# Projections in quarters and a later bank release in a transformer layer's attention

## The edit

The two projections of a pair of heads were computed in two halves, at steps 1 and 2 of heads 1 to 4. Now each is computed in four quarters (one for each block of 128 of the contraction), at steps 1 to 4, and its bank is listed as free again at step 6, not 4. The first projection for the next image, in head 7, was in halves at steps 2 and 3; now a quarter is at step 1, one at step 2 and two at step 3. Each waits for as many splits of x as it has blocks to read. Heads 2 and 4 compute the first scores of the next head in the order PLAIN: one a step from step 0, two in step 5. The upper and lower splits of pairs 2 and 3 stand one to three steps later, with a few unchanged.

```diff
-        PROJECT = {(0, 0): (0, 1, (0, 1)), (0, 1): (1, 1, (0,)), (0, 2): (1, 1, (1,)),
-                   (1, 1): (0, 2, (0,)), (1, 2): (0, 2, (1,)), (2, 1): (1, 2, (0,)), (2, 2): (1, 2, (1,)),
-                   (3, 1): (0, 3, (0,)), (3, 2): (0, 3, (1,)), (4, 1): (1, 3, (0,)), (4, 2): (1, 3, (1,)),
-                   (7, 2): (0, 4, (0,)), (7, 3): (0, 4, (1,)), (7, 5): (1, 4, (0,)), (7, 6): (1, 4, (1,))}
+        PROJECT = {(0, 0): (0, 1, (0, 1, 2, 3)), (0, 1): (1, 1, (0, 1)), (0, 2): (1, 1, (2, 3)),
+                   (7, 1): (0, 4, (0,)), (7, 2): (0, 4, (1,)), (7, 3): (0, 4, (2, 3)),
+                   (7, 5): (1, 4, (0, 1)), (7, 6): (1, 4, (2, 3))}
+
+        PROJECT.update({(h, t + 1): (1 - h % 2, (h + 3) // 2 if h % 2 else h // 2 + 1, (t,))
+                        for h in range(1, 5) for t in range(KC)})
         FILLING = [((), (0,)), ((), (1,)), ((2,), (3,)), ((4,), (5,)), ((), (6,)), ((), (7,)), ((), ()), ((), ())]
-        EVEN = [((), (0,)), ((1,), (2,)), ((3,), (4,)), ((), (5,)), ((), (6,)), ((), (7,)), ((), ()), ((), ())]
         ODD = [((), ()), ((0,), (1,)), ((2,), (3,)), ((), (4,)), ((), (5,)), ((), (6,)), ((), (7,)), ((), ())]
         PLAIN = [((), (0,)), ((), (1,)), ((), (2,)), ((), (3,)), ((), (4,)), ((5,), (6,)), ((), (7,)), ((), ())]
-        FIRST = [FILLING, ODD, EVEN, ODD, EVEN, PLAIN, PLAIN, [((), ())] * TILES]
+        FIRST = [FILLING, ODD, PLAIN, ODD, PLAIN, PLAIN, PLAIN, [((), ())] * TILES]
...
         UPPER = {(0, 4): (1, K_EVEN), (0, 5): (1, Q_BOTH), (0, 6): (1, K_ODD),
-                 (2, 3): (2, K_EVEN), (2, 5): (2, Q_BOTH), (2, 6): (2, K_ODD),
-                 (4, 3): (3, K_EVEN), (4, 5): (3, Q_BOTH), (4, 6): (3, K_ODD)}
+                 (2, 5): (2, K_EVEN), (2, 7): (2, Q_BOTH), (3, 0): (2, K_ODD),
+                 (4, 5): (3, K_EVEN), (4, 7): (3, Q_BOTH), (5, 0): (3, K_ODD)}
         LOWER = {(0, 5): (1, K_EVEN), (1, 1): (1, Q_BOTH), (1, 2): (1, K_ODD),
-                 (2, 4): (2, K_EVEN), (3, 1): (2, Q_BOTH), (3, 2): (2, K_ODD),
-                 (4, 4): (3, K_EVEN), (4, 7): (3, Q_BOTH), (5, 1): (3, K_ODD)}
+                 (2, 6): (2, K_EVEN), (3, 1): (2, Q_BOTH), (3, 2): (2, K_ODD),
+                 (4, 6): (3, K_EVEN), (5, 0): (3, Q_BOTH), (5, 1): (3, K_ODD)}
         UPPER_X = {(5, 1): 0, (5, 3): 1, (5, 6): 2, (6, 2): 3}
         LOWER_X = {(6, 7): 0, (7, 0): 1, (7, 1): 2, (7, 2): 3}
...
-                    elif (h, t - 2) in PROJECT and 1 in PROJECT[h, t - 2][2] and (h, t - 2) != (0, 0):
+                    elif (h, t - 2) in PROJECT and KC - 1 in PROJECT[h, t - 2][2] and (h, t - 2) != (0, 0):
                         yield "staged", 2 * PROJECT[h, t - 2][1] + PROJECT[h, t - 2][0]
...
-                            pe.wait_ge(x_split, b * KC + KC // 2 * (max(parts) + 1))
+                            pe.wait_ge(x_split, b * KC + (max(parts) + 1))
                         if 0 in parts:
                             freed(b, "J", 2 * c + i)
                         project(b + c // PAIRS, i, c % PAIRS, parts)
```

More of the change, by code:

```diff
@@ L665, in image @@
                             i, c, parts = PROJECT.get((h, t), (None, None, ()))
-                            if 1 in parts and c < PAIRS:
+                            if KC - 1 in parts and c < PAIRS:
                                 stage(b, i, c)
-                            elif 1 in parts and has_next:
+                            elif KC - 1 in parts and has_next:
                                 stage(b + 1, i, 0)
@@ L836, in project @@
                 def project(b, i, c, parts, first=False):
[L838 to L851, removed]
+                    if 0 in parts:
+                        pe.wait_ge(wqk_landed[i], b * (PAIRS * 16) + (c + 1) * 16)
+                    for k in parts:
+                        if first:
+                            pe.wait_ge(first_x_lo, k + 1)
+                        for w, xs in ((0, x_hi), (0, x_lo), (1, x_hi)):
+                            for n in range(2):
+                                mm = nc.tensor.matmul(staging(b, i, c)[:, n, 0:HALF], w_qk[:, i, w, k, :],
+                                                      xs[:, k, n * HALF:(n + 1) * HALF],
+                                                      start=(k == 0 and w == 0 and xs is x_hi),
+                                                      stop=(k == KC - 1 and w == 1))
+                    if KC - 1 in parts:
+                        mm.then_inc(qk_ready, 1)
                 def project_v(b, t):
@@ L988, in _ @@
                     nc.tensor.matmul(u_bank(j), table, onehot[:, j * CH:(j + 1) * CH], start=True, stop=True).then_inc(u_ready, 1)
-                project(0, 0, 0, (0, 1), first=True)
+                project(0, 0, 0, range(KC), first=True)
                 pe.wait_ge(u_copied, NCH)
-                project(0, 1, 0, (0, 1), first=True)
+                project(0, 1, 0, range(KC), first=True)
                 for k in range(0, KC, 2):
```

## What the kernel has to compute

```python
q, k, v = heads(x_seq @ w_q + b_q), heads(x_seq @ w_k + b_k), heads(x_seq @ w_v + b_v)
bias = (dist_bias[dist_idx] + dir_bias[dir_idx]).transpose(2, 0, 1)
scores = jnp.einsum('bhid,bhjd->bhij', q, k) / jnp.sqrt(jnp.float32(DK))
attn = jax.nn.softmax(scores + bias[None], axis=-1)
ctx = jnp.einsum('bhij,bhjd->bhid', attn, v)
attn_out = _layer_norm(ctx @ w_o + b_o + x_seq, ln1_g, ln1_b)
h = jax.nn.gelu(attn_out @ w1 + b1, approximate=False)
out = _layer_norm(h @ w2 + b2 + attn_out, ln2_g, ln2_b)
```

## The kernel as it stood

| what | before |
|---|---|
| median of 3 runs | 3488.16 us |
| profiled execution, its own time | 3489.38 us |
| span of the profile | 3487.7 us |
| PE busy | 3300.7 us (95%) |
| DVE busy | 1963.3 us (56%) |
| ACT busy | 1763.0 us (51%) |
| POOL busy | 1924.0 us (55%) |

### One profiled run, no edit

One profiled execution on the slowest core, in us unless ns is written; L12 is line 12 of the kernel. 1 busy time (PEld: TensorE's weight loads), 2 busy tenths in 40 slices (PEclk: granted clock), 3 DMA queues, 4 the chain that ended last, 5 costly groups with the idle time before them and its releaser, 6 DMA issues. The chain is left out here.

```text
span 3487.7 us, 48717 instructions
## 1 busy us (share of the span) xinstructions
PE 3300.7 (95%) x15762; PEld 2673.5 (77%) x15762; DVE 1963.3 (56%) x3030; ACT 1763.0 (51%) x2277; POOL 1924.0 (55%) x1137
## 2 busy tenths in 40 slices
PE   6899999999999999999999689999999999999998
PEld 4677767767777777677677488888888888888886
DVE  3675775766766757857667744444444444444443
ACT  2675775775756757757757543332223333322332
POOL 2685776776766857767767634344333333433331
PEclk9999999999999999999999899999999999999999
DMA  6663453544543534535445321111111111111110
GB/s 175 114 147 77 104 131 91 139 95 97 137 98 85 145 77 104 129 93 139 97 100 132 111 67 46 41 41 42 48 36 36 36 45 41 41 45 45 36 30 16
DMA packets 127786, 288.52 MB, mean 83 GB/s; under 512 B 34070, under 2 KB 57878, under 8 KB 127510
## 3 DMA queue, kind: packets, MB, share of 16 engines
q1 hardware_dynamic: 119562, 269.33, 30.7%
q10 hardware_dynamic: 8032, 16.82, 2.1%
HBM read 163.33 MB, written 36.08 MB: 57 GB/s over the span
## 5 line engine op out<-in xcount | busy, mean ns | idle before, releaser
L471 POOL TENSOR_TENSOR p_lo<-probs,p_hi 120x900 fp32r<-120x900 f32 (+1 forms) x512 | 1085.5, 2133 | 456.2 <-ACT p_hi L591 406.1
L725 DVE TENSOR_TENSOR probs<-st,bias 120x900 f32<-120x900 f32 (+1 forms) x512 | 556.3, 1091 | 268.2 <-PE st L898 218.4
L710 DVE CUSTOM_DVE_ANT_0 st<-st,bias 120x900 f32<-120x900 f32 x512 | 561.8, 1105 | 231.4 <-PE st L871 221.1
L1341 ACT ACTIVATE g<-h_ps,b_col 128x384 f32<-128x384 f32 (+1 forms) x304 | 175.7, 578 | 971.2 <-PE h_ps L1531 971.2
L1424 DVE TENSOR_TENSOR h_lo<-g,h_hi 128x384 fp32r<-128x384 f32 (+1 forms) x304 | 213.0, 701 | 755.4 <-ACT h_hi L1346 751.1
L585 ACT ACTIVATE probs<-probs 120x900 f32<-120x900 f32 (+1 forms) x512 | 486.0, 949 | 178.3 <-DVE probs L725 174.5
L591 ACT ACTIVATE p_hi<-probs 120x900 fp32r<-120x900 f32 (+1 forms) x512 | 490.7, 958 | 45.1 <-ACT probs L585 3.1
L1164 POOL TENSOR_TENSOR res<-res,g_row 128x512 f32<-128x512 f32 (+1 forms) x111 | 152.5, 1402 | 474.0 <-PE z_ps L1519 460.3
L1545 PE MATMUL y_ps<-w_hi,h_hi 128*128 128x512 f32 (+1 forms) x912 | 366.6, 402 | 3.5 <-DVE h_lo L1424 2.4
L1545 PE MATMUL y_ps<-w_hi,h_lo 128*128 128x512 f32 (+1 forms) x912 | 359.7, 394 | 0.0
L1545 PE MATMUL y_ps<-w_lo,h_hi 128*128 128x512 f32 (+1 forms) x912 | 359.0, 394 | 0.0
(11 more groups left out here) (136 smaller groups left out, 6062.5 us busy)
## 6 DMA issues: line engine op xcount, KB each, us to landing
bias<-skew SPq DMA_DIRECT2D x256, 210.9 KB, 4.7
w_qk<-qk_weights SPq DMA_DIRECT2D x60, 512.0 KB, 5.4
q_hi<-q_hi SPq DMA_DIRECT2D x128, 225.0 KB, 3.9
x_lo<-x_t SPq DMA_DIRECT2D x32, 450.0 KB, 5.5
k_hilo<-k_padded SPq DMA_DIRECT2D x64, 225.0 KB, 2.8
k_hi<-k_padded SPq DMA_DIRECT2D x64, 225.0 KB, 4.5
k_hilo<-qk_lo SPq DMA_DIRECT2D x64, 225.0 KB, 3.7
q_lom<-qk_lo SPq DMA_DIRECT2D x64, 225.0 KB, 4.3
```

Of the source, the lines that this page charges most:

```text
L471: nc.gpsimd.tensor_tensor(p_lo[0:m, s % LO_RING], probs[0:m, s % FULL_RING], p_hi[0:m, s % HI_RING].bitcast(F32), ALU.subtract).then_inc(l ...
L710: nc.vector.tensor_tensor_reduce(a, a, window(h, TILE, top), 1.0, -3e38, ALU.add, ALU.max, maxima[:, t:t + 1]).then_inc(maxed, 1)
L725: nc.vector.tensor_tensor(halves(probs[0:m, s % FULL_RING, :]), ring[HELD["S", s]][0:m, :, 0:HALF], window(h, m, top), ALU.add).then_inc(b ...
```

## On the chip

Slower: a run takes 1.5% more time than it did.

The changed kernel takes 3538.82 us, the median of 4 runs (3536.28 to 3540.85), against 3488.23 us for the kernel before in the same session: 50.6 us more, a ratio of 1.0147 with a 95% interval of 1.013 to 1.0165. The forecast was 3505 us in a range of 3488 to 3520: the direction held, the size did not. The profiled execution took 3536.28 us, with a span of 3534.6 us.

What follows compares the result with a forecast made beforehand. The prediction took TensorE to set attention's pace, so the change could only move waits. In heads 1 to 5, 16 us gained and 16 us lost cancel; head 7 loses 19 us, giving 3505 us, range 3488 to 3520.

Steps and rivals of the forecast that it cites:

- the sum for heads 1 to 5: Heads 1 to 5: 2 us per image gained and 2 us lost, 16 us each over eight images, cancelling.
- The stall in head 7: Head 7, step 1: next image's projection waits for bank 1's bias addition 4.6 us, 2.2 more than before.
- the sum of 19 us: Head 7: longer bank wait plus late last split of x, 2.7 us in each of seven images.
- the last split of x: Head 7, step 3: this split comes late for the projection by some 0.5 us.
- The bank shortage in heads 2 and 4: Step 5, two first scores on two banks: a bank is wanted after about 1.2 us, free after 1.99; 0.8 us a head.
- a wait that goes: Even heads: spreading the first scores ends one short bank wait in each, about 0.35 us.
- The small waits that the prediction added for the odd heads: Odd heads: small waits that, with 0.8 us a head from the held bank, make 2 us lost per image.
- The gain in head 3: Even-key split moves from step 4 to 6 of head 2, before head 3's longer steps; 1.41 us wait for lower probabilities.
- The rival to the forecast: Head 5's GpSimd waits go, step 5 costs nothing, heads 1 to 5 gain over 30 us: 3475 us; faster by over 0.2%: 0.1.

## Looking back

### Why the prediction was right in direction and wrong in size

**The main cause, which the prediction left out.** The 50.6 us come mainly from a wait at the start of head 5. TensorE wants q of the last pair of heads for head 6's first scores as its second job there, and the change placed ScalarE's split of that q behind the last exponentials of head 4. TensorE waits 3.67 us (3.22 us in the last image), and head 5 grows from 24.6 to 28.7 us, 35.4 us over the trace: 28.9 us are the wait, 16.6 us are more busy time of TensorE at a lower clock (a granted clock of 0.83 to 0.94 over head 5, against 1.00), and other waits gave 10.1 us back. With the split one step earlier and nothing else altered the kernel took 3494.9 us in place of 3538.8; with only the late splits of this q and of the odd keys put into the kernel before, it took 3522.5 us in place of 3489.4.

The step that failed is the sum for heads 1 to 5. The prediction set 16 us of gain against 16 us of loss there and let them cancel; measured, these heads grew by 32.2 us, 35.4 of head 5 less a small gain of the others. It followed what the moved splits mean for GpSimd (which got better) but has no term for TensorE as the reader of ScalarE's split. TensorE runs about 3 us ahead: "step 7 of head 4" on ScalarE ends after step 0 of head 5 has begun on TensorE.

The page "Trainium Architecture — The Big Picture" of the Trainium skill, section "Inside one NeuronCore", says that each engine has its own instruction stream and that the streams meet only through semaphores. The trace agrees: an instruction named for step 7 on one engine started at 965.94 us, 3.35 us after step 0 of the next head had started on the other (962.59).

**The stall in head 7, right; its sum, partly by luck.** The prediction followed the rotation of the three banks and found that the next image's projection, moved to step 1, would meet the bank that the same step's scores had just filled: a stall of 4.6 us in place of 2.4. Measured: 4.39 us in place of 2.41. The stall grew by 1.98 us, against 2.2 forecast. That the sum of 19 us met the 19.6 us of the two traces is partly luck: 13.9 us (seven times 1.98) are the longer wait, 8.0 us are more busy time of TensorE at a lower clock, which the prediction had not counted, and other waits gave 2.3 us back. With this projection alone put back, the changed kernel took 3523.6 us. A smaller term failed: 0.5 us a time for the last split of x. That split took only 1.30 us and ended at 1026.38, before TensorE came to the blocks of step 3 at 1026.76.

**The bank shortage in heads 2 and 4, right.** Holding the projection's bank through step 5 was to cost 0.8 us where two first scores fall into that step, less 0.35 us for a wait that goes. Measured: 0.45 and 0.41 us a head, 7 us in all. The changed kernel's timeline at step 5 of head 2 shows it, first scores to first scores in the same bank, 1.99 us apart:

```profile
901.74 0.58 PE L871 MATMUL st<-k_padded,q_hi 128*120 128x450 f32 x2
...
903.73 0.67 PE L871 MATMUL st<-k_padded,q_hi 128*120 128x450 f32 x2 [0.59 <-DVE maxima L711]
```

The small waits that the prediction added for the odd heads did not come. No run changed the bank's release alone, so this rests on the timeline.

**The gain in head 3, right.** The wait of 1.41 us for lower probabilities, caused by a GpSimd split in the short steps, was to go. Head 3 became 1.57 us shorter, 12.0 us in all. With only GpSimd's split of the even keys moved to step 6 of head 2 in the kernel before, head 3 fell by 1.64 us and the kernel from 3489.4 to 3482.1 us.

**Head 5's old waits.** The rival to the forecast, that head 5 would lose its waits for GpSimd and heads 1 to 5 gain over 30 us, came true in its first half: these waits (1.07, 0.28 and 1.17 us in one image) went. But the wait for ScalarE's copy of the context in the same head grew from 0.97 us to between 1.57 and 2.53 us. With the split of q one step earlier it was 2.21 to 2.29 us, and the granted clock over head 5 was 0.93 in seven of eight images, against 1.00 before. So without the wait for q head 5 is 24.1 us, only 0.4 us below before. ScalarE's split of the odd keys, which the change moved into step 0 of head 5, now stands ahead of that copy; that it is the reason was not tested. With the split of q one step earlier and the next image's projection put back, the kernel took 3487.1 us against 3491.4: the rest of the change is worth 0.1%, not the 30 us of that rival.

### What to carry to other kernels

When an instruction moves in one engine's program, list its readers on the other engines and compare times, not step numbers: here the engines were 3 us apart, about one step (head 5 before took 24.6 us for eight), and one ScalarE instruction a step too late cost over 40 us. A buffer that is always handed out at one fixed place in a rotation must be traced again for each new order of uses. And where a helper engine keeps up with short steps only just, its extra work belongs next to the long steps: that move alone gained 0.25%.

### What the runs showed of the hardware

**A VectorE split waits while GpSimd is in one.** Four splits of x of the same shape stand in one head 7 of the changed kernel. From its timeline, with what GpSimd did (a fourth, at 1015.64, took 2.28 us):

```profile
1011.62 2.14 POOL L472 TENSOR_TENSOR p_lo<-probs,p_hi 120x900 fp32r<-120x900 f32 x1 [0.26 <-ACT p_hi L592]
...
1012.91 1.80 DVE L732 TENSOR_TENSOR x_lo<-x_lo,x_hi 128x900 fp32r<-128x900 f32 x1
...
1014.89 2.08 POOL L472 TENSOR_TENSOR p_lo<-probs,p_hi 60x900 fp32r<-60x900 f32 x1 [1.12 <-ACT p_hi L592]
...
1017.91 2.10 POOL L472 TENSOR_TENSOR p_lo<-probs,p_hi 120x900 fp32r<-120x900 f32 x1 [0.94 <-ACT p_hi L592]
...
1018.85 2.12 DVE L732 TENSOR_TENSOR x_lo<-x_lo,x_hi 128x900 fp32r<-128x900 f32 x1
...
1023.30 2.13 POOL L472 TENSOR_TENSOR p_lo<-probs,p_hi 120x900 fp32r<-120x900 f32 x1 [3.28 <-PE ct L926]
...
1025.08 1.30 DVE L732 TENSOR_TENSOR x_lo<-x_lo,x_hi 128x900 fp32r<-128x900 f32 x1
```

The split at 1025.08 overlapped with GpSimd's by 0.35 us (1023.30 + 2.13 = 1025.43) and took 1.30 us. The one at 1015.64 overlapped by 1.33 us (until 1016.97) and took 2.28 us. Take the overlap off and 0.95 us are left both times; the other two give 0.95 and 0.96. So VectorE made no progress while GpSimd's instruction ran. With the 2.28 us of the one at 1015.64, the split at 1025.08 would have ended at 1027.36, 0.6 us after TensorE came to the blocks that need it (1026.76). The prediction had counted 0.5 us for this; with 1.30 us nothing was left of it. The page "SBUF — State Buffer" of the Trainium skill, section "Who interferes with whom", says that a VectorE instruction with two inputs in SBUF contends with a GpSimd instruction that reads SBUF, that the shared ports are an exclusive lock, and that the order of issue decides who blocks. The trace agrees, with 0.95 us plus the overlap where GpSimd had started first. The bias additions, which read one input from PSUM, took 1.08 to 1.10 us whatever GpSimd did.

**The clock can fall after short stalls.** Soon after the waits of 3.67 and 4.39 us matmul pairs took 0.95 us in place of 0.57. It also happened after one of 2.26 us, in the run with the split of q earlier. That wait, and two stretches, after it and later (length, busy times, granted clock, DMA share, GB/s):

```profile
958.34 1.01 PE L922 MATMUL ct<-p_hi,v_hi 120*65 120x450 f32 x2 [2.26 <-ACT ctx_sb L609]
```

```profile
958.34:961.80 3.46, 3.46 (x10) 2.53 (x11) 0.01 (x1) 2.76 (x4) 3.24 (x2) 0.53 0.76 158
962.30:965.00 2.70, 2.70 (x15) 2.16 (x14) 2.29 (x4) 2.21 (x4) 2.54 (x3) 1.00 0.10 23
```

The first stretch is near the lower level of 1.2 GHz, the second at 2.4. In the first, 10 matmuls took 3.46 us. At the later rate (15 in 2.70 us, 0.18 us each) they would have taken 1.8, so a stall after which the clock falls carries about 1.7 us more behind it here. It does not always fall. After a wait of 2.34 us for the same copy in the changed kernel the pairs went on at 0.57 us:

```profile
978.47 0.63 PE L922 MATMUL ct<-p_hi,v_hi 120*65 120x450 f32 x2 [2.34 <-ACT ctx_sb L609]
```

In the kernel before, the wait of 2.41 us in head 7 was followed by the lower clock in four images of seven and not in the other three. Two of them, from the end of that wait:

```profile
1234.85:1237.55 2.70, 2.70 (x7) 2.44 (x8) 2.70 (x3) 1.69 (x2) 1.52 (x2) 0.50 0.00 0
1713.92:1716.62 2.70, 2.70 (x13) 2.45 (x14) 2.70 (x3) 1.69 (x2) 1.52 (x2) 1.00 0.00 0
```

With the wait at 4.39 us it was followed by the lower clock in all seven. What decides it for one and the same wait was not settled.

The page "TensorE: Matmul & The Clock Gate" of the Trainium skill, section "What's actually happening", says that the clock has these two states and that recent activity decides between them; the granted clocks of 0.53 and 0.50 against 1.00 in the rows agree.
